# Attention with the class key as streamed columns, pairs of heads carried across sequences, and value products in two column groups

### What does this kernel compute?

```python
B, S, _ = x.shape                      # 16, 257, 256;  x is layer-normalised
Q, K, V = (proj(W_Q), proj(W_K), proj(W_V))        # 16 heads of 16
Q = _apply_rope(Q, cos, sin)
K = _apply_rope(K, cos, sin)
scores = jnp.einsum('bhsd,bhtd->bhst', Q, K) / jnp.sqrt(jnp.float32(D_K))
causal = jnp.tril(jnp.ones((S, S), dtype=bool))
scores = jnp.where(causal[None, None], scores, -jnp.inf)
attn = jax.nn.softmax(scores, axis=-1)
out = jnp.einsum('bhst,bhtd->bhsd', attn, V)
out = out.transpose(0, 2, 1, 3).reshape(B, S, D_MODEL)
return jnp.einsum('bsd,ed->bse', out, W_O)         # in the next stage of the kernel
```

### Which lines change?

The class key becomes two extra columns ahead of the keys of a sequence (the second of them counts, the first is never read), and the score matmuls stream 258 and 130 columns instead of 256 and 128, so class score, maximum, exponential and sum come with the rest; the sixteen class matmuls and their copy are gone, and two small VectorE copies a round pick the class probabilities out. The turned keys are copied by VectorE, after ScalarE's copy of the queries. A pair is now heads h and h+2, each with its own 32 rows of the output's PSUM bank, and the value matmuls alternate between them. The scores of the next sequence's first pair are computed in the last round, and the last pair's value products in the next sequence's first round. Not shown below: the same regrouping of heads in the splits, the value tile and the class keys, the new columns in turn and in the exponentials, and prepare, which takes the sums without adding the class share.

```diff
+    KC = 2 + 2 * P
+    B_KEYS, A_KEYS = slice(1, KC), slice(KC + 1, KC + 2 + P)
...
-        qkT = [m.sb(f"qkT{b}", [P, R, 2, 2, P], F32R) for b in range(2)]
-        sc = m.sb("sc", [P, 2, AH])
...
+        qT = [m.sb(f"qT{b}", [P, R, 2, P], F32R) for b in range(2)]
+        kT = [m.sb(f"kT{b}", [P, R, KC], F32R) for b in range(2)]
...
+        def first_head(r):
+            return 4 * (r // 2) + r % 2
+
+        def heads(r):
+            return slice(first_head(r), first_head(r) + 3, 2)
...
+            def place_class_key(n, nb):
+                if later(n, 2):
+                    pool.wait_ge(s_done, R * (n - 1))
+                nc.gpsimd.tensor_copy(kT[nb][:, :, 0:2],
+                                      class_keys[:, :, bass.ds(n, 1)].broadcast_to([P, R, 2])).then_inc(class_col, 1)
...
-            def class_scores(n, nb):
-                pe.wait_ge(qk_copied, R * n + R + 1)
-                pe.wait_ge(pT_copied, R * n + 1)
-                for s in range(2):
-                    for g in range(R):
-                        last = nc.tensor.matmul(ps_c[:, s, 2 * g:2 * g + 2], qkT[nb][:, g, 0, s, :],
-                                                class_keys[:, g, :, bass.ds(n, 1)].bitcast(F32R),
-                                                start=True, stop=True)
-                last.then_inc(sc_done, 1)
-
             def scores(n, nb, r):
                 b = r % 2
-                pe.wait_ge(exp_done, R * n + r)
-                q = [qkT[nb][64 * hh:64 * hh + K, r, 0] for hh in range(2)]
-                k = [qkT[nb][64 * hh:64 * hh + K, r, 1] for hh in range(2)]
+                if r == 0:
+                    pe.wait_ge(class_col, n + 1)
+                pe.wait_ge(q_copied, R * n + r + 2)
+                pe.wait_ge(k_copied, R * n + r + 2)
+                pe.wait_ge(exp_done, R * n + r + 1)
+                q = [qT[nb][64 * hh:64 * hh + K, r] for hh in range(2)]
+                k = [kT[nb][64 * hh:64 * hh + K, r] for hh in range(2)]
                 for hh in range(2):
-                    nc.tensor.matmul(ps_s[b][:, hh, 0:P], q[hh][:, 0, :], k[hh][:, 0, :], start=True, stop=False)
+                    nc.tensor.matmul(ps_s[b][:, hh, 0:KC], q[hh][:, 1, :], k[hh][:, :], start=True, stop=False)
                 for hh in range(2):
-                    nc.tensor.matmul(ps_s[b][:, hh, P:3 * P], q[hh][:, 1, :], k[hh].rearrange("p s t -> p (s t)"),
+                    nc.tensor.matmul(ps_s[b][:, hh, KC:KC + 2 + P], q[hh][:, 0, :], k[hh][:, 0:2 + P],
                                      start=False, stop=False)
                 for hh in range(2):
-                    last = nc.tensor.matmul(
-                        ps_s[b][:, hh, 0:3 * P].rearrange("p (c t) -> p c t", c=3)[:, 0:3:2, :],
-                        ident16[:, :], hidden[:, :, :], start=False, stop=True)
+                    diagonal = ps_s[b][:, hh, 2 + P:2 + P + 2 * (2 + P)].rearrange("p (c t) -> p c t", c=2)
+                    last = nc.tensor.matmul(diagonal[:, :, 0:P], ident16[:, :], hidden[:, :, :],
+                                            start=False, stop=True)
                 last.then_inc(s_done, 1)
...
-                to = ps_o[32 * (r % 4):32 * (r % 4) + 32, r // 4, :]
+                group = 2 * (r // 2 % 2)
                 p = pT[r % 2]
+                to = [ps_o[32 * (group + hh):32 * (group + hh) + 32, r // 4, :] for hh in range(2)]
+                v = [[vz[nb][:, s, r, hh, :, :].rearrange("p t j -> p (t j)") for hh in range(2)] for s in range(2)]
                 for hh in range(2):
-                    nc.tensor.matmul(to, vz[nb][:, 0, r, hh, :, :].rearrange("p s j -> p (s j)"), p[:, hh, 0:2 * P],
-                                     start=hh == 0 and r < 4, stop=False, skip_group_check=True)
-                    last = nc.tensor.matmul(to[:, P:2 * P], vz[nb][:, 1, r, hh, :, :].rearrange("p s j -> p (s j)"),
-                                            p[:, hh, 2 * P:3 * P], start=False, stop=False, skip_group_check=True)
+                    nc.tensor.matmul(to[hh], v[0][hh], p[:, hh, 0:2 * P], start=r in (0, 2), stop=False,
+                                     skip_group_check=True)
+                for hh in range(2):
+                    last = nc.tensor.matmul(to[hh][:, P:2 * P], v[1][hh], p[:, hh, 2 * P:3 * P],
+                                            start=False, stop=False, skip_group_check=True)
                 last.then_inc(pv_done, 1)
...
             def sequence(n, nb):
-                class_scores(n, nb)
-                scores(n, nb, 0)
                 for r in range(R):
                     if r + 1 < R:
                         scores(n, nb, r + 1)
+                    elif exists(n + 1):
+                        scores(n + 1, 1 - nb, 0)
+                    if r == 1:
+                        turn(n, r)
                     if exists(n + 1):
                         turn_qk(n + 1, r)
-                    turn(n, r)
-                    if r == 0 and not (isinstance(n, int) and n == 0):
-                        add_class(n - 1)
+                    if r != 1:
+                        turn(n, r)
                     if r:
                         values(n, nb, r - 1)
-                values(n, nb, R - 1)
+                    elif later(n):
+                        values(n - 1, 1 - nb, R - 1)
+                        add_class(n - 1)
 
             for r in range(R):
                 turn_qk(0, r)
+            scores(0, 0, 0)
+            values(NB - 1, 1, R - 1)
...
-            def copy_qk(n, nb, r):
+            act.sem_inc(q_copied, 1)
+
+            def copy_q(n, nb, r):
                 act.wait_ge(turned, R * n + r + 1)
-                nc.scalar.activation(qkT[nb][:, r], ps_n[:, :, :, :], ACT.Copy).then_inc(qk_copied, 1)
+                nc.scalar.activation(qT[nb][:, r], ps_n[:, 0, :, :], ACT.Copy).then_inc(q_copied, 1)
...
+            def copy_k(n, nb, r):
+                dve.wait_ge(q_copied, R * n + r + 2)
+                nc.vector.tensor_copy(kT[nb][:, r, 2:KC].rearrange("p (s t) -> p s t", s=2), ps_n[:, 1, :, :])\
+                    .then_inc(k_copied, 1)
+
             def maxima(n, r):
+                b = r % 2
                 mx_steps.round(R * n + r)
                 dve.wait_ge(s_done, R * n + r + 1)
-                two = slice(2 * r, 2 * r + 2)
-                nc.vector.tensor_reduce(mx[:, two, 0], ps_s[r % 2][:, :, 0:P], axis=AX.X, op=ALU.max)
-                mx_steps.then_wait(nc.vector.tensor_reduce(mx[:, two, 1], ps_s[r % 2][:, :, P:3 * P],
+                nc.vector.tensor_reduce(mx[:, b, :, 0], ps_s[b][:, :, A_KEYS], axis=AX.X, op=ALU.max)
+                mx_steps.then_wait(nc.vector.tensor_reduce(mx[:, b, :, 1], ps_s[b][:, :, B_KEYS],
                                                            axis=AX.X, op=ALU.max))
-                mx_steps.then_wait(nc.vector.tensor_tensor(mx[:, two, :], mx[:, two, :],
-                                                           sc[:, :, two].rearrange("p q h -> p h q"), ALU.max))
-                nc.vector.tensor_scalar(nmx[:, two, :], mx[:, two, :], -QK, None, ALU.mult).then_inc(nmx_done, 1)
-
-            def copy_pT(n, r):
+                nc.vector.tensor_scalar(nmx[:, b, :, :], mx[:, b, :, :], -QK, None, ALU.mult).then_inc(nmx_done, 1)
+
+            def copy_pT(n, nb, r):
                 dve.wait_ge(pT_done, R * n + r + 3)
-                if r >= 2:
+                if later(n) or r >= 2:
                     dve.wait_ge(pv_done, R * n + r - 1)
-                elif not isinstance(n, int) or n > 0:
-                    dve.wait_ge(pv_done, R * n)
                 nc.vector.tensor_copy(pT[r % 2][:, :, :], ps_t[:, :, 0:3 * P]).then_inc(pT_copied, 1)
+                nc.vector.tensor_copy(pc[nb][:, 0, heads(r)], pr[r % 2][:, :, KC + 1])
+                nc.vector.tensor_copy(pc[nb][:, 1, heads(r)], pr[r % 2][:, :, 1]).then_inc(pc_done, 1)
...
-                first = isinstance(n, int) and n == 0
-                dve.wait_ge(sc_done, n + 1)
-                nc.vector.tensor_copy(sc[:, :, :], ps_c).then_inc(sc_copied, 1)
-                dve.wait_ge(sc_copied, n + 1)
-                maxima(n, 0)
                 for r in range(R):
                     if r + 1 < R:
                         maxima(n, r + 1)
-                    else:
-                        dve.wait_ge(nmx_done, R * n + R)
-                        nc.vector.tensor_tensor(pc[:, :, :], sc[:, :, :], mx[:, :, :].rearrange("p h q -> p q h"),
-                                                ALU.subtract).then_inc(sc_less, 1)
-                    if r == 0 and not first:
+                    elif exists(n + 1):
+                        maxima(n + 1, 0)
+                    if r != 1 and exists(n + 1):
+                        copy_k(n + 1, 1 - nb, r)
+                    if r == 0 and later(n):
                         prepare(n - 1, 1 - nb)
-                    copy_pT(n, r)
-                    if r == 0 and not first:
```

(145 more changed lines are left out.)

29 lines of the change are left out of this document (15 added, 14 removed).

### What does the profiler show before the change?

One profiled execution on the slowest core, in us unless ns is written; L12 is line 12 of the kernel. 1 busy time (PEld: TensorE's weight loads), 2 busy tenths in 40 slices (PEclk: granted clock), 3 DMA queues, 4 the chain that ended last, 5 costly groups with the idle time before them and its releaser, 6 DMA issues. The chain is left out here.

```text
span 2882.2 us, 38792 instructions
## 1 busy us (share of the span) xinstructions
PE 2415.4 (84%) x12021; PEld 1902.1 (66%) x12038; DVE 1827.1 (63%) x3782; ACT 993.0 (34%) x2544; POOL 886.2 (31%) x1440
## 2 busy tenths in 40 slices
PE   7967888856789999999999998688999999846665
PEld 4645767745678888888888887566666666623333
DVE  5847999955445555555555557774566565568887
ACT  1213333322223333333232232114555555434444
POOL 2548888832700000000000017354333333112121
PEclk9988999975999999999999999897989899968887
DMA  2121000010242333234454423000000000010000
GB/s 59 59 90 82 0 0 0 1 39 11 103 176 101 122 131 109 107 129 179 182 182 175 180 75 101 14 2 3 5 4 4 4 4 4 5 51 15 13 15 13
DMA packets 60008, 183.42 MB, mean 64 GB/s; under 512 B 8782, under 2 KB 47247, under 8 KB 53408
## 3 DMA queue, kind: packets, MB, share of 16 engines
q1 hardware_dynamic: 42784, 155.18, 14.9%
q0 software_dynamic: 6272, 16.85, 1.8%
q10 hardware_dynamic: 10880, 10.49, 1.0%
HBM read 148.85 MB, written 33.64 MB: 63 GB/s over the span
## 5 line engine op out<-in xcount | busy, mean ns | idle before, releaser
L1235 PE MATMUL ex_ps_up<-ex_xT,ex_wt 128*128 128x256 f32 x2560 | 573.0, 380 | 15.2 <-DMA ex_b<-experts_b_dram 15.2
L1235 PEld LDWEIGHTS ex_ps_up<-ex_xT,ex_wt 128*128 128x128 f32 x2560 | 481.4, 190 | 87.2 <-issue 21.7
L1207 POOL DMA_INDIRECT ex_routed<-ys_dram,place x66 | 66.5, 1008 | 939.4 <-DMA ys_dram<-ex_yrow 919.6
L1323 DVE SCALAR_TENSOR_TENSOR ex_gl<-ex_ps_up,ex_wt,ex_x 128x256 f32<-128x256 f32 x320 | 140.1, 479 | 265.6 <-ACT ex_x L1276 265.6
L1235 PE MATMUL ex_ps_up<-ex_xT,shared_w 128*128 128x256 f32 x1088 | 245.4, 382 | 4.1 <-DVE ex_glc L1327 3.4
L1276 ACT ACTIVATE ex_x<-ex_ps_up,ex_wt 128x256 f32<-128x256 f32 x320 | 134.4, 471 | 277.3 <-PE ex_ps_up L1235 277.3
L1235 PEld LDWEIGHTS ex_ps_up<-ex_xT,shared_w 128*128 128x128 f32 x1088 | 207.3, 192 | 33.5 <-issue 4.5
L1281 ACT ACTIVATE ex_th<-ex_glc 128x256 f32<-128x256 f32 x228 | 95.0, 417 | 360.6 <-DVE ex_glc L1327 360.6
L1729 POOL CAST at_pad<-qkv 128x64 fp32r (+1 forms) x512 | 99.7, 240 | 324.1 <-PE at_ps_n L1768 324.1
L527 POOL TENSOR_TENSOR rec_nrm<-rec_ss,rec_half 128x65 f32<-128x65 f32 x16 | 172.6, 10785 | 16.5 <-DVE rec_ss L717 16.5
L587 PE MATMUL rec_ps_sk<-rec_T,rec_ident 128*128 128x264 f32 (+1 forms) x480 | 131.0, 434 | 52.4 <-DVE rec_T L733 52.2
(11 more groups left out here) (287 smaller groups left out, 4921.3 us busy)
## 6 DMA issues: line engine op xcount, KB each, us to landing
ex_wt<-experts_dram SPq DMA_DIRECT2D x40, 2568.0 KB, 9.1
xs_dram<-rec_zero_rows SPq DMA_DIRECT2D x10, 1024.0 KB, 12.2
ex_xrow<-xs_dram SPq DMA_DIRECT2D x40, 256.0 KB, 3.0
ys_dram<-ex_yrow ACTq DMA_DIRECT2D x40, 256.0 KB, 3.1
ex_b<-experts_b_dram SPq DMA_DIRECT2D x41, 128.0 KB, 3.3
tok_xa<-tok_x_dram SPq DMA_DIRECT2D x16, 260.0 KB
tok_xr<-tok_xr_dram SPq DMA_DIRECT2D x16, 256.0 KB, 2.8
out_dram<-ff_res SPq DMA_DIRECT2D x32, 128.0 KB, 1.7
```

Source lines behind the costliest of these rows:

```text
L1235: last = nc.tensor.matmul(ps_up[h % 2][:, w, k, :], w13[t.w][:, c, w, k, h * P:(h + 1) * P], xT[t.b][:, c, :], start=c == 0, stop=c == 1)
L1323: last = nc.vector.scalar_tensor_tensor(gl[:, k, :], ps_up[h % 2][:, 0, k, :], b13[t.w][:, h, 0, k:k + 1], x3[:, k, :], ALU.add, ALU.mult)
```

### What were the times without the change?

| | |
|---|---|
| Median of three runs | 2880.92 us |
| Profiled execution, own time / span | 2884.02 / 2882.2 us |
| Attention, stretch 1960 to 2525 us (565 us): busy | PE 520.23, PEld 377.54, DVE 334.35, ACT 297.15, POOL 179.13 us |
| Granted TensorE clock in that stretch (1.0 is full speed) | 0.89 |
| The same for all of the program | 0.907 |
| VectorE in prepare and finish, all sequences (L1929 to L1938) | 11.3 + 3.6 + 5.7 + 7.1 + 8.3 + 2.8 us |
| TensorE in add_class, all sequences (L1828, L1833) | 31.1 + 15.0 us |

### Did it help?

Run time went down by 5.3%.

The changed kernel takes 2726.58 us (median of four runs, 2725.32 to 2728.90) against 2879.73 us before: ratio 0.9468, 95% interval 0.9452 to 0.9485, 153 us less. The profiled execution has a span of 2723.4 us and a granted TensorE clock of 0.922 over the whole program (0.907 before).

The account below looks back on a forecast made before the run. TensorE bounds the old round; afterwards TensorE and VectorE are both nearly full. Rounds of 24 us plus a 4 us seam make 28 us a sequence, 7.2 less; sixteen times that is 116, minus 6 gives 110 less: 2771 us, within 2733 to 2816.

Parts of the forecast that it names:

- The value products: Inner round: four matmuls in one column group filling 1.42 us, forecast to lose 0.45 us, with TensorE at 2.8 us.
- The round of 3.0 us: Inner round: both engines nearly full, with waits between them 3.0 us in place of 3.26, 24 us a sequence.
- an allowance for waits: Inner round: 0.2 us for waits between two nearly full engines, within the 3.0 us.
- VectorE as the second limit: Inner round: VectorE's 2.38 us loses 0.18, gains 0.32 for keys and two copies of 0.1 to 0.18: about 2.8.
- The seam of 4 us: Between sequences: class scores and drain go; add_class at 2.9 us, prepare, finish and some waiting stay, 4 us against 9.2.
- The 6 us taken off for seams that run less well: Whole attention: 6 us subtracted from the 116 us gain for seams that run less well, leaving 110 us.
- the lower clock: Old seam: TensorE at its lower clock for part of the 9.2 us, granted 0.89 over the stretch; no separate price.
- The slower ending: Value matmuls don't overlap, key copy adds 0.5 us in series: round 3.8, seam 5.5, 2891 us; chance of slower 0.03.

### Why the direction was forecast right and the size too small

The forecast was 110 us less: inner rounds of 3.0 us in place of 3.26, and 4 us in place of 9.2 at each seam between two sequences. The kernel came out 153 us faster, 6 us outside the range. The main cause of the gain is that TensorE, which bounds the inner rounds, has less to do and less to wait for in two places:

- The value products of the two heads of a pair run side by side in two column groups, and an inner round falls from 3.26 to about 2.71 us (2.61 and 2.81 in turn). With both heads put back into one column group, and nothing else, the kernel took 59 us more.
- The pairs run on across sequences, and the seam shrinks from 9.2 to 3.6 us, with a clock that no longer falls there (granted 1.00 over a sequence, 0.90 before). With the pipeline drained at the end of each sequence, and nothing else, the kernel took 76 us more; about 26 of them are TensorE's clock.

Step by step:

- **The value products: mis-sized, and the step that failed.** The forecast round of 3.0 us counts on 2.8 us for TensorE, with 0.45 us off the 1.42 of the products. That term was the author's estimate, and no run shows it: the products fell to 0.77 us, 0.65 less, nearly half. The order in which they were issued hardly mattered; head by head they still took 0.78 us and the kernel 2732 us against 2727. With both heads in one column group they took 1.41 us, a round 3.22 and the kernel 2785.3 us. Nor did they keep that order: issued as 256, 128, 256, 128 columns, both 256-column ones (from 2151.44 us) stand in the trace ahead of both 128-column ones (from 2151.90 us).

  The trace of the kernel before already held a sign of it. The products of its last two rounds stand next to each other, and where the second head's last matmul of one round meets the first one of the next, in another column group, the two run at once:

```profile
2203.09 0.62 PE L1817 MATMUL at_ps_o<-at_pT,at_vz 128*32 128x256 f32 x2
...
2204.20 0.27 PE L1819 MATMUL at_ps_o<-at_pT,at_vz 128*32 128x128 f32 x1
2204.22 0.40 PE L1817 MATMUL at_ps_o<-at_pT,at_vz 128*32 128x256 f32 x1
2204.31 0.27 PE L1819 MATMUL at_ps_o<-at_pT,at_vz 128*32 128x128 f32 x1
...
2205.63 1.95 PE L1776 MATMUL at_ps_t<-class_keys,at_qkT 128*128 x16
```

  Both entries of the 128-column matmul lie beside the first entry of the 256-column one, and the sixteen entries fill 2.54 us, from 2203.09 to 2205.63, where twice 1.42 is 2.84.
- **The round of 3.0 us: that step, and an allowance for waits twice too large.** TensorE's work came to 2.6 us, not 2.8. The 0.2 us for waits between two nearly full engines was only needed in every other round, for exponentials (47 waits of TensorE's weight loads, 16.4 us in all from 1984 to 2364 us). Eight rounds of sixteen sequences make 0.29 x 128 = 37 us of the 43 that were missed: two thirds of it the products, one third the waits.
- **VectorE as the second limit: its work was priced about right, its role in the rounds was not.** The key copy took 0.43 us against 0.32 forecast, the two small copies 0.16 each. VectorE looks full in the timeline of an inner round. But with the key copy moved to ScalarE, its busy time fell by 35 us and the kernel stayed at 2727.8 us. In the inner rounds it bounds nothing; at the seam it does.
- **The seam of 4 us: near in its sum, by parts that were off in opposite ways.** It measures 25.3 - 8 x 2.71 = 3.6 us. The forecast put 2.9 us on adding the class token's share (add_class, with its transposes) and 1.1 on waiting. Measured are 1.5 us for add_class, as the clock stays up, and 2.2 us of TensorE's waiting for VectorE: 1.2 for the reciprocals of the sums (prepare), and 1.0 ahead of the first value products, for the division (finish), which ends at 2167.30 us, 0.11 before they start. That the two errors nearly cancel is luck. The last 6 us of the missed 43 are 16 x 0.4 us here. The 6 us taken off for seams that run less well were no error in sum: sixteen times 10.0 us would be 160, and the kernel gained 153.
- **What the seam's gain consists of was not seen.** The prediction named the lower clock but gave it no price. With the pipeline drained at each sequence the kernel took 2802.2 us, 76 more than with the pairs running on, and the granted clock of the attention fell from 1.00 to 0.90. With TensorE's two waits of that kernel filled by useless matmuls the clock stayed at 1.00 and the time was 2772.1 us. So about 26 us of the 76 are the clock, the rest the filling and emptying of the pipeline.

  For the kernel before, rows at a granted clock of 0.50 and the same ones at 1.00 give an estimate of the clock's price. These three pieces of its seam

```profile
2211.60 1.54 PE L1805 MATMUL at_ps_t<-at_ident,at_pr 128*128 128x128 f32 x6 [1.64 <-ACT at_pr L1881]
2213.05 2.07 PE L1828 MATMUL at_ps_o<-at_ident,at_o 128*128 128x128 f32 x8
2214.91 1.01 PE L1833 MATMUL at_ps_n<-at_ident,at_rdx 128*128 128x128 f32 x4
```

  take 0.82, 1.16 and 0.60 us in the changed kernel, from 2163.0 to 2166.0 us: 2.0 us less a seam, some 30 us of the 153. What brought the clock down in that kernel is not shown. There it fell ahead of the wait of 1.64 us: it was 1.00 from 2181.7 to 2208.8 us and 0.50 from 2209.0 to 2215.6. In the 25 us before it fell TensorE had no wait longer than 0.2 us, and the last it did were the sixteen small class matmuls and the next scores. The class matmuls, which the change removes too, are a cause that no run tested.
- **The slower ending** (products that don't overlap, and the key copy in series with TensorE, 2891 us) did not come. Even with one column group the round was 3.22 us: the key copy found room beside TensorE.

The two parts undone together cost 120 us by the medians, 125 by the ratios, against 134 and 130 for the sum: they add up, within what these runs can tell. The remaining 30 us or so are argued, not shown. The largest piece at hand is the class scores: sixteen small matmuls that took 1.95 us at the start of each sequence, 31 us in all, became two columns, and no run put these back alone.

### What carries over to other kernels?

Narrow matmuls (outputs of 32 rows here) should alternate between column groups of the output; two groups nearly halved their time here (1.42 to 0.77 us), and no care for their order was needed (0.78 us head by head). Where TensorE bounds a loop, look at the seams between its outer steps with the granted clock beside them: a wait there can be paid once as the wait and again in the matmuls behind it, at the lower clock (2.08 us in place of 1.16 for add_class, granted 0.50). An engine that shows no idle time isn't yet the limit: one run with 0.4 us of work a round taken off VectorE told that it wasn't. And before taking a guess at what two instructions do side by side, look for a place in the trace at hand where two such instructions already meet.

### What was new about the hardware?

- Fp32 matmuls in different column groups ran side by side, in both of their entries: eight entries in 0.77 us against 1.42. Issued head by head they took 0.78 us and ran out of the order of issue (128-column ones of one head, from 2151.90 us, behind 256-column ones of the other that were issued later).
- Waits of 1.94 and 1.28 us in the first round of each sequence went with a granted clock of 0.90 over the attention; the matmuls between the two were still at full speed (1.00), those behind the second at half (0.50; 2.08 us for eight entries in place of 1.16). With useless matmuls in both waits the clock stayed at 1.00, which was worth about 26 us. With single waits of 1.2 and 1.0 us left, as in the changed kernel, it stayed at 1.00 too. Which of the two longer waits matters was not tried.
- The clock fell without a long wait ahead of it in the kernel before: from 1.00 up to 2208.8 us to 0.50 from 2209.0 us, behind 25 us in which TensorE had no wait longer than 0.2 us, with sixteen small matmuls (1.95 us) near their end.
